# Wide attention in a new order: keys beside scores, values beside queries

## The chip, the cores and the metric

The kernel runs on one core of a Trainium2 chip. The metric is the time of one execution on the device in microseconds (us); for the kernel before, three runs gave a median of 1873.79 us (1873.24 to 1873.85). A core has five engines that follow programs of their own and meet at semaphores: TensorE (PE; its weight loads are shown apart, as PEld), VectorE (DVE), ScalarE (ACT), GpSimd (POOL) and SyncE (SP, which here starts DMAs).

## What is computed

The reference runs four layers over x, 8 batches of 256 tokens of width 128, each an attention over a context (8 batches of 512 tokens of width 96) followed by a feed-forward part, each with a layer norm before and a residual around it. The change touches the attentions of layers 2 and 3, which differ in the number of heads alone:

```python
def _L3_xattn_ref(hidden_states, encoder_hidden_states, Wq, Wk, Wv, Wo, bo):
    HEADS = 16                      # 8 in layer 2
    DIM_HEAD = 64
    ...
    q = hidden_states @ Wq
    k = encoder_hidden_states @ Wk
    v = encoder_hidden_states @ Wv
    ...
    scores = jnp.einsum('bhsd,bhkd->bhsk', q, k) * scale
    probs = jax.nn.softmax(scores, axis=-1)
    out = jnp.einsum('bhsk,bhkd->bhsd', probs, v)
    ...
    out = out @ Wo + bo
```

## The kernel before

The program is a row of stages, each with one instruction stream per engine, written by hand; the order in the source is the order on the engine, and semaphores join them. Both wide attentions come from one function, `wide_attention`, whose tiles are named l2a_... and l3a_... in the profile. Its work is cut into cycles of one batch b and one pair of heads c; C is the number of pairs, 4 in layer 2 and 8 in layer 3. With 8 batches there are 32 and 64 cycles.

A cycle holds work on three pairs at once. For its own pair, TensorE makes the scores (`scores`, L1370 on): for each of two query tiles and two heads a product of 128 queries with 512 keys, into four PSUM banks, the four units u = 0 to 3. Queries and keys are split into a high and a low part (q_hi, q_lo, k_hi, k_lo), so that three matmuls add up to one product. A head has 64 dimensions, so a score matmul uses a tile of 64 rows of TensorE's array, and the two heads stand in its two halves. VectorE takes the maxima (`maxima`), ScalarE the exponentials with their sums (`exps`), VectorE inverts the sums (`invert`, two units each), and GpSimd multiplies the probabilities by them (L1333, one instruction per unit, in place).

For the pair before (c - 1), TensorE transposes the four units (`turned`, four transposes each, into two banks in turn); VectorE copies units 0 and 2 out, ScalarE units 1 and 3 (both functions are called `keep_turned`). For the pair before that (c - 2), TensorE multiplies probabilities and values (`weighted`, 16 matmuls on column tiles of 64, into bank work[0]), and VectorE keeps the result (`keep_o`).

For the pair to come (c + 1), TensorE projects keys (`project_k`, three matmuls into work[1]), queries (`project_q`, three into work[0]) and half of the values of two pairs (`project_v`, six into work[1]). ScalarE takes out k_hi, q_hi and the values (`keep_k`, `keep_q`, `keep_v`), VectorE forms k_lo and q_lo (`k_low`, `q_low`). Since the banks are shared, `project_v` waits until k_lo is made, `project_q` until `keep_o` is done, `project_k` until the values before are kept, and the next `scores` wait for q_lo, k_lo and the exponentials of the same banks.

Two places of a batch are special. In cycle c = 1, TensorE ends with `joined`, the output projection of the batch before, once `keep_v` has freed work[1]; VectorE then adds it to the tokens (`update`). In cycle c = C - 2, GpSimd splits the next batch's context behind its four products (`split_ctx`: a copy, c_hi, c_lo), and in the batch's last cycle, c = C - 1, `project_k` is the first to use it and waits:

```python
                if c == 0:
                    e.wait_ge(m.c_lo_ready, b + 1)
```

GpSimd takes the products in the order of the units, with a wait for VectorE's inversion ahead of units 0 and 2:

```python
                for c in range(C):
                    for u in range(UNITS):
                        if u % 2 == 0:
                            e.wait_ge(m.rinv_ready, 2 * (C * b + c) + u // 2 + 1)
```

Of the kernel before, what the change touches and what calls it, by code (L numbers as in the profile page):

```python
# [126 lines left out]
def wait(e, sem, count):  # L127

    if not isinstance(count, int) or count > 0:
        e.wait_ge(sem, count)  # L130
# [1137 lines left out]
def wide_attention(nc, g, name, HEADS, z, wq, wk, wv, wo, bo):  # L1268
# [7 lines left out]
    with ExitStack() as scope:  # L1276
# [65 lines left out]
        def _(e):  # L1342
# [38 lines left out]
            def turned(b, c, u):  # L1381
                n = C * b + c
                e.wait_ge(m.prob_ready, UNITS * n + u + 1)
                wait(e, m.pT_kept_act if u % 2 else m.pT_kept_dve, 2 * n + u // 2)
                for t in range(KT):
                    last = e.transpose(tps[u % 2][:, t * P:(t + 1) * P], prob[slot(c, u)][:, t * P:(t + 1) * P], g.ident)  # L1386
                last.then_inc(m.turned, 1)
# [21 lines left out]
            def turn(b, more):  # L1409
                first = is_first(b)  # L1410
                for c in range(C):
                    n = C * b + c
                    ahead = c + 1 < C or more
                    nb, nc_ = b + (c + 1) // C, (c + 1) % C
                    scores(b, c)
                    if c >= 2 or not first:
                        if c == 2:
                            wait(e, m.x_updated, 2 * b - 1)
                        weighted(b + (c - 2) // C, (c - 2) % C)
                    if ahead:  # L1420
                        if c == 2:
                            wait(e, m.x_updated, 2 * b)
                        e.wait_ge(m.v_kept, n + 1)
                        project_k(nb, nc_)
                    turn_c = (b + (c - 1) // C, (c - 1) % C)
                    turns_here = c >= 1 or not first
                    if turns_here:
                        turned(*turn_c, 0)
                    if ahead:
                        wait(e, m.o_kept, n - 1)  # L1430
                        project_q(nb, nc_)
                    if turns_here:
                        turned(*turn_c, 1)
                        turned(*turn_c, 2)
                    if ahead:
                        e.wait_ge(m.k_lo_ready, n + 2)
                        project_v(nc_)
                    if turns_here:
                        turned(*turn_c, 3)
                    if c == 1 and not first:  # L1440
                        e.wait_ge(m.q_lo_ready, n + 2)
                        e.wait_ge(m.v_kept, n + 2)
                        joined(b - 1)
# [13 lines left out]
        @block.scalar  # L1457
        def _(e):
            def keep_q(n):
                e.wait_ge(m.q_projected, n + 1)  # L1460
                wait(e, m.scores_ready, 2 * n)
                e.activation(q_hi[:, :], work[0][:, 0:T], ACT.Copy, scale=SCALE).then_inc(m.q_hi_ready, 1)

            def keep_k(n):
                e.wait_ge(m.k_projected, n + 1)
                wait(e, m.scores_ready, 2 * n)
                e.activation(k_hi[:, :], work[1][:, :], ACT.Copy).then_inc(m.k_hi_ready, 1)

            def keep_v(n, c):
                e.wait_ge(m.v_projected, n + 1)  # L1470
                e.activation(v[:, c % 2 * 2:c % 2 * 2 + 2, c // 2 * 256:(c // 2 + 1) * 256],  # L1471
                             work[1][:, :].rearrange("p (t d) -> p t d", t=2), ACT.Copy).then_inc(m.v_kept, 1)

            def exps(b, c, u):
                n, at = C * b + c, slot(c, u)
                if u % 2 == 0:
                    e.wait_ge(m.max_ready, 2 * n + u // 2 + 1)
                wait(e, m.turned, UNITS * (n - 2) + u + 1)
                e.activation(prob[at][:, :], bank(u), ACT.Exp, bias=nmax[:, at:at + 1],  # L1479
                             accum_out=rsum[:, at:at + 1]).then_inc(m.exp_ready, 1)  # L1480

            def keep_turned(b, c, u):
                n = C * b + c
                e.wait_ge(m.turned, UNITS * n + u + 1)
                wait(e, m.o_ready, n - 1)
                e.activation(pT[c % 2][:, :, u % 2, u // 2 * P:u // 2 * P + P],  # L1486
                             tps[u % 2][:, :].rearrange("p (t q) -> p t q", q=P), ACT.Copy).then_inc(m.pT_kept_act, 1)

            def turn(b, more):
                first = is_first(b)  # L1490
                for c in range(C):
                    n = C * b + c
                    ahead = c + 1 < C or more
                    turn_c = (b + (c - 1) // C, (c - 1) % C)
                    turns_here = c >= 1 or not first
                    exps(b, c, 0)
                    exps(b, c, 1)
                    exps(b, c, 2)
                    if ahead:
                        keep_k(n + 1)  # L1500
                    exps(b, c, 3)
                    if ahead:
                        keep_q(n + 1)
                    if turns_here:
                        keep_turned(*turn_c, 1)
                    if ahead:
                        keep_v(n + 1, (c + 1) % C)
                    if turns_here:
                        keep_turned(*turn_c, 3)

            keep_q(0)
            keep_k(0)
            keep_v(0, 0)
            turns(e, turn)
            keep_turned(B - 1, C - 1, 1)
            keep_turned(B - 1, C - 1, 3)

        @block.vector
        def _(e):
# [37 lines left out]
            def turn(b, more):  # L1557
                first = is_first(b)
                for c in range(C):
                    n = C * b + c  # L1560
                    ahead = c + 1 < C or more
                    turn_c = (b + (c - 1) // C, (c - 1) % C)
                    turns_here = c >= 1 or not first
                    maxima(b, c, 0)
                    maxima(b, c, 1)
                    if c >= 2 or not first:
                        keep_o(b + (c - 2) // C, (c - 2) % C)
                    invert(b, c, 0)
                    if turns_here:
                        keep_turned(*turn_c, 0)  # L1570
                    if ahead:
                        k_low(n + 1)
                    invert(b, c, 1)
                    if ahead:
                        q_low(n + 1)
                    if turns_here:
                        keep_turned(*turn_c, 2)
                    if c == 1 and not first:
                        update(b - 1)

# [1681 lines left out]
```

## Time and profile before

| What | Value |
|---|---|
| Median of three runs | 1873.79 us |
| Profiled execution | 1871.88 us |
| Its span, first to last instruction | 1870.1 us |
| TensorE busy | 1557.4 us, 83% |
| VectorE, ScalarE, GpSimd busy | 1045.2, 950.9, 590.6 us |
| First to last scores of l2a | 785.8 to 1049 us |
| First to last scores of l3a | 1241.7 to 1762 us |

The span is the stretch that the trace covers; all times below are counted from its start. A busy share is a mean over all stages and does not say what bounds one of them; for that the rows of a single cycle are read in order of time. Matmuls are pipelined: the shown duration of one reaches beyond the start of the next, so the starts are what is counted. A row such as "x4" merges neighbours of one kind. What stands in brackets behind a row is how long the engine was idle before it, and who ended that.

### The profile page before, as it was taken

To read this page: it belongs to the slowest core of one execution; us is meant where nothing else is said; L and a number is where in the kernel's file an instruction comes from. 1 tells how busy PE (TensorE), PEld (TensorE's weight loads), DVE (VectorE), ACT (ScalarE), POOL (GpSimd) and SP (SyncE) were. 2 spreads that over 40 slices of the span, in tenths; PEclk is the share of its full clock that TensorE was granted. 3 is DMA by queue.
4 is the path that set the end of the run, shared out by engine and by line. 5 is a ranking of instruction groups with operands and counts; after the bars stand their busy time and mean duration, and the time that the engine had idled before them with its cause. 6 is when DMAs were issued, how large, how long until landed. Compare 5 with 4: busy or idle time off the path is not lost. (4 is left out here: it accounts for less than half of the span.)

```text
span 1870.1 us, 31276 instructions
## 1 busy us (share of the span) xinstructions
PE 1557.4 (83%) x10048; PEld 1095.1 (59%) x10055; DVE 1045.2 (56%) x2397; ACT 950.9 (51%) x2019; POOL 590.6 (32%) x584
## 2 busy tenths in 40 slices
PE   3999974797267629599999779859999999999968
PEld 2555534696135317477777547647777777777646
DVE  3666636336557561566656556666666666666520
ACT  2887851332456444266656343236666656666510
POOL 3333312000000010355555320055455545545400
PEclk8999995898579858699999989969999999999955
DMA  5200000000000002000000000000000000000010
GB/s 154 72 0 0 1 1 0 1 1 23 1 0 0 0 23 68 1 1 0 0 0 0 1 0 1 1 1 1 1 1 0 0 0 0 0 0 1 1 40 28
DMA packets 28724, 19.85 MB, mean 11 GB/s; under 512 B 9121, under 2 KB 25701, under 8 KB 28646
## 3 DMA queue, kind: packets, MB, share of 16 engines
q1 hardware_dynamic: 26342, 17.82, 3.4%
q10 hardware_dynamic: 2304, 1.05, 0.2%
q8 instruction: 42, 0.69, 0.2%
q14 instruction: 36, 0.29, 0.1%
HBM read 17.81 MB, written 1.05 MB: 10 GB/s over the span
## 5 line engine op out<-in xcount | busy, mean ns | idle before, releaser
L1333 POOL TENSOR_TENSOR l3a_prob<-l3a_prob,l3a_rinv 128x512 f32<-128x512 f32 x256 | 260.8, 1040 | 249.7 <-DVE l3a_rinv L1538 244.2
L1479 ACT ACTIVATE l3a_prob<-l3a_scores_ps,l3a_nmax 128x512 f32<-128x512 f32 x256 | 173.2, 683 | 137.9 <-DVE l3a_nmax L1532 137.9
L1532 DVE TENSOR_REDUCE l3a_nmax<-l3a_scores_ps 128x2 f32<-128x1024 f32 x128 | 150.9, 1220 | 87.6 <-PE l3a_scores_ps L1377 87.5
L1333 POOL TENSOR_TENSOR l2a_prob<-l2a_prob,l2a_rinv 128x512 f32<-128x512 f32 x128 | 130.3, 1040 | 123.6 <-DVE l2a_rinv L1538 122.3
L746 ACT ACTIVATE l0a_prob<-l0a_scores_ps,l0a_k_scale 128x1024 f32<-128x1024 f32 x128 | 142.4, 1114 | 37.7 <-PE l0a_pv_ps L640 35.0
L1386 PE MATMUL l3a_turned_ps<-const,l3a_prob 128*128 128x128 f32 x1024 | 156.4, 276 | 3.0 <-DVE l3a_probT L1544 0.9
L1386 PEld LDWEIGHTS l3a_turned_ps<-const,l3a_prob 128*128 128x128 f32 x1024 | 118.5, 141 | 26.7 <-DVE l3a_probT L1544 11.9
L1397 PE MATMUL l3a_work_ps<-l3a_probT,l3a_v 128*64 128x256 f32 x1024 | 124.7, 386 | 1.6 <-ACT l3a_probT L1486 0.9
L1479 ACT ACTIVATE l2a_prob<-l2a_scores_ps,l2a_nmax 128x512 f32<-128x512 f32 x128 | 86.6, 683 | 73.7 <-DVE l2a_nmax L1532 73.7
L1544 DVE COPY l3a_probT<-l3a_turned_ps 128x512 f32<-128x512 f32 x128 | 87.8, 686 | 56.5 <-PE l3a_turned_ps L1386 56.4
L1397 PEld LDWEIGHTS l3a_work_ps<-l3a_probT,l3a_v 128*64 128x64 f32 x1024 | 68.4, 137 | 51.7 <-issue 23.5
L1532 DVE TENSOR_REDUCE l2a_nmax<-l2a_scores_ps 128x2 f32<-128x1024 f32 x64 | 75.6, 1220 | 41.1 <-PE l2a_scores_ps L1377 41.0
L626 PE MATMUL l0a_scores_ps<-l0a_qS,l0a_kS 128*128 128x512 f32 x256 | 91.6, 440 | 0.2
L640 PE MATMUL l0a_pv_ps<-l0a_prob,l0a_v 128*32 128x256 f32 x1024 | 81.7, 391 | 0.8 <-ACT l0a_prob L746 0.8
L289 POOL TENSOR_TENSOR l1f_front_all_rstd<-l1f_front_all_var_eps,neg_half 128x8 f32<-128x8 f32 x4 | 6.7, 1676 | 236.8 <-DVE l1f_front_all_var_eps L261 236.8
L1386 PE MATMUL l2a_turned_ps<-const,l2a_prob 128*128 128x128 f32 x512 | 78.0, 276 | 2.3 <-DVE l2a_probT L1544 0.9
L1486 ACT ACTIVATE l3a_probT<-l3a_turned_ps 128x512 f32<-128x512 f32 x128 | 76.9, 601 | 4.8 <-PE l3a_turned_ps L1386 4.8
L1172 ACT ACTIVATE l0f_experts_hidden<-l0f_experts_hidden_ps,vectors 128x512 f32<-128x512 f32 x64 | 43.0, 687 | 59.6 <-PE l0f_experts_hidden_ps L1133 59.5
L1386 PEld LDWEIGHTS l2a_turned_ps<-const,l2a_prob 128*128 128x128 f32 x512 | 58.8, 141 | 14.8 <-DVE l2a_probT L1544 6.5
L1196 DVE SCALAR_TENSOR_TENSOR l0f_experts_acc<-l0f_experts_y_ps,l0f_experts_gate_chunk,l0f_experts_acc 128x128 f32<-128x128 f32 x112 | 31.5, 344 | 59.7 <-PE l0f_experts_y_ps L1149 59.7
L1397 PE MATMUL l2a_work_ps<-l2a_probT,l2a_v 128*64 128x256 f32 x512 | 62.3, 386 | 1.6 <-ACT l2a_probT L1486 0.9
L1471 ACT ACTIVATE l3a_v<-l3a_work_ps 128x512 f32<-128x512 f32 x64 | 38.2, 597 | 48.8 <-PE l3a_work_ps L1364 48.8
(597 smaller groups left out, 3860.6 us busy)
## 6 DMA issues: line engine op xcount, KB each, us to landing
l1f_w<-in_L_ffn_w SPq DMA_DIRECT2D x16, 256.0 KB, 2.9
ctx_rows<-in_ctx SPq DMA_DIRECT2D x1, 1536.0 KB, 6.8
w_l_w<-in_L_ffn_W SPq DMA_DIRECT2D x1, 1024.0 KB
l3f_experts_w<-in_L_ffn_W SPq DMA_DIRECT2D x16, 64.0 KB, 1.8
l3f_experts_w<-in_L_ffn_W ACTq DMA_DIRECT2D x16, 64.0 KB, 2.0
out_x<-x_tokens SPq DMA_DIRECT2D x1, 1024.0 KB, 4.5
w_l_wq<-in_L_xattn_Wq SPq DMA_DIRECT2D x1, 512.0 KB
w_l_wo<-in_L_xattn_Wo SPq DMA_DIRECT2D x1, 512.0 KB
```

Of the source, the lines that this page charges most:

```text
L626: last = e.matmul(sc[n % 2][:, half * 512:half * 512 + 512], kS[:, grp, t * P:(t + 1) * P], qS[:, grp, 2 * half:2 * half + 2, :], start=Tr ...
L640: last = e.matmul(pvps[grp % 2][32 * j:32 * j + 32, 0:T], v[:, t, GH * grp + j, :], prob[n % 2][:, j * T:(j + 1) * T], start=t == 0, stop= ...
L746: e.activation(prob[n % 2][:, :], sc[n % 2][:, :], ACT.Exp, scale=kscale[:, n % KT:n % KT + 1]).then_inc(m.prob_ready, 1)
L1172: e.activation(h[x % 4][:, f, :], hps[n % (2 * FT)][:, :], ACT.Gelu, bias=g.l0_b1[:, n:n + 1]).then_inc(m.act_ready, 1)
L1333: e.tensor_tensor(prob[n][:, :], prob[n][:, :], bcast(rinv[:, n:n + 1], [P, S]), ALU.mult).then_inc(m.prob_ready, 1)
L1386: last = e.transpose(tps[u % 2][:, t * P:(t + 1) * P], prob[slot(c, u)][:, t * P:(t + 1) * P], g.ident)
L1397: last = e.matmul(work[0][HD * h:HD * h + HD, 0:T], v[:, t, head], pT[c % 2][:, t, h, :], start=t == 0, stop=t == KT - 1, tile_position=(0 ...
L1471: e.activation(v[:, c % 2 * 2:c % 2 * 2 + 2, c // 2 * 256:(c // 2 + 1) * 256], work[1][:, :].rearrange("p (t d) -> p t d", t=2), ACT.Copy) ...
L1479: e.activation(prob[at][:, :], bank(u), ACT.Exp, bias=nmax[:, at:at + 1], accum_out=rsum[:, at:at + 1]).then_inc(m.exp_ready, 1)
L1486: e.activation(pT[c % 2][:, :, u % 2, u // 2 * P:u // 2 * P + P], tps[u % 2][:, :].rearrange("p (t q) -> p t q", q=P), ACT.Copy).then_inc( ...
L1532: e.tensor_reduce(nmax[:, at:at + 2], sps[:, i * 1024:(i + 1) * 1024].rearrange("p (h k) -> p h k", h=2), AX.X, ALU.max, negate=True).then ...
L1544: e.tensor_copy(pT[c % 2][:, :, u % 2, u // 2 * P:u // 2 * P + P], tps[u % 2][:, :].rearrange("p (t q) -> p t q", q=P)).then_inc(m.pT_kept ...
```

## The change

It reorders the calls in the three turn functions of TensorE, ScalarE and VectorE. GpSimd's part and all instructions, waits and buffers stay. The lines behind it have numbers two lower.

```diff
@@ TensorE
                     scores(b, c)
-                    if c >= 2 or not first:
-                        if c == 2:
-                            wait(e, m.x_updated, 2 * b - 1)
-                        weighted(b + (c - 2) // C, (c - 2) % C)
                     if ahead:
                         if c == 2:
                             wait(e, m.x_updated, 2 * b)
                         e.wait_ge(m.v_kept, n + 1)
                         project_k(nb, nc_)
+                    if c >= 2 or not first:
+                        if c == 2:
+                            wait(e, m.x_updated, 2 * b - 1)
+                        weighted(b + (c - 2) // C, (c - 2) % C)
                     if turns_here:
                         turned(*turn_c, 0)
+                        turned(*turn_c, 1)
                     if ahead:
                         wait(e, m.o_kept, n - 1)
                         project_q(nb, nc_)
-                    if turns_here:
-                        turned(*turn_c, 1)
-                        turned(*turn_c, 2)
-                    if ahead:
                         e.wait_ge(m.k_lo_ready, n + 2)
                         project_v(nc_)
                     if turns_here:
+                        turned(*turn_c, 2)
                         turned(*turn_c, 3)
@@ ScalarE
                     exps(b, c, 0)
+                    if ahead:
+                        keep_k(n + 1)
                     exps(b, c, 1)
                     exps(b, c, 2)
-                    if ahead:
-                        keep_k(n + 1)
-                    exps(b, c, 3)
+                    if turns_here:
+                        keep_turned(*turn_c, 1)
                     if ahead:
                         keep_q(n + 1)
-                    if turns_here:
-                        keep_turned(*turn_c, 1)
+                    exps(b, c, 3)
                     if ahead:
                         keep_v(n + 1, (c + 1) % C)
@@ VectorE
                     maxima(b, c, 1)
+                    if ahead:
+                        k_low(n + 1)
                     if c >= 2 or not first:
                         keep_o(b + (c - 2) // C, (c - 2) % C)
                     invert(b, c, 0)
                     if turns_here:
                         keep_turned(*turn_c, 0)
                     if ahead:
-                        k_low(n + 1)
-                    invert(b, c, 1)
-                    if ahead:
                         q_low(n + 1)
                     if turns_here:
                         keep_turned(*turn_c, 2)
+                    invert(b, c, 1)
```

TensorE in a cycle of l3a before, from the last scores to the first matmul of the values (L1397 is `weighted`, L1353 to L1355 the keys, L1386 the transposes, L1345 to L1347 the queries, L1362 the values):

```order
L1377 MATMUL l3a_scores_ps<-l3a_k_hi,l3a_q_lo 128x512 x2
L1397 MATMUL l3a_work_ps<-l3a_probT,l3a_v 64x256 x8
L1353 MATMUL l3a_work_ps<-l3a_c_hi,l3h_wk_hi 128x512
L1354 MATMUL l3a_work_ps<-l3a_c_hi,l3h_wk_lo 128x512
L1355 MATMUL l3a_work_ps<-l3a_c_lo,l3h_wk_hi 128x512
L1386 MATMUL l3a_turned_ps<-const,l3a_prob 128x128 x4
L1345 MATMUL l3a_work_ps<-l3h_z_hi,l3h_wq_hi 128x256
L1346 MATMUL l3a_work_ps<-l3h_z_hi,l3h_wq_lo 128x256
L1347 MATMUL l3a_work_ps<-l3h_z_lo,l3h_wq_hi 128x256
L1386 MATMUL l3a_turned_ps<-const,l3a_prob 128x128 x8
L1362 MATMUL l3a_work_ps<-l3h_wv_hi,l3a_c_hi 128x256
```

The same place now:

```order
L1377 MATMUL l3a_scores_ps<-l3a_k_hi,l3a_q_lo 128x512 x2
L1353 MATMUL l3a_work_ps<-l3a_c_hi,l3h_wk_hi 128x512
L1354 MATMUL l3a_work_ps<-l3a_c_hi,l3h_wk_lo 128x512
L1355 MATMUL l3a_work_ps<-l3a_c_lo,l3h_wk_hi 128x512
L1397 MATMUL l3a_work_ps<-l3a_probT,l3a_v 64x256 x8
L1386 MATMUL l3a_turned_ps<-const,l3a_prob 128x128 x8
L1345 MATMUL l3a_work_ps<-l3h_z_hi,l3h_wq_hi 128x256
L1346 MATMUL l3a_work_ps<-l3h_z_hi,l3h_wq_lo 128x256
L1347 MATMUL l3a_work_ps<-l3h_z_lo,l3h_wq_hi 128x256
L1362 MATMUL l3a_work_ps<-l3h_wv_hi,l3a_c_hi 128x256
```

The keys moved ahead of `weighted`, the transposes of unit 1 ahead of the queries, and the transposes of unit 2 behind the values.

VectorE in one cycle of l3a before, from the maxima to the copy of unit 2 (L1549 is `keep_o`, L1538 `invert`, L1544 `keep_turned`, L1527 `k_low`, L1522 `q_low`):

```order
L1532 TENSOR_REDUCE l3a_nmax<-l3a_scores_ps 128x2 x2
L1549 COPY l3a_oT<-l3a_work_ps 128x256
L1538 RECIPROCAL l3a_rinv<-l3a_rsum 128x2
L1544 COPY l3a_probT<-l3a_turned_ps 128x4x128
L1527 TENSOR_TENSOR l3a_k_lo<-l3a_work_ps,l3a_k_hi 128x512
L1538 RECIPROCAL l3a_rinv<-l3a_rsum 128x2
L1522 SCALAR_TENSOR_TENSOR l3a_q_lo<-l3a_work_ps,l3a_q_hi 128x256
L1544 COPY l3a_probT<-l3a_turned_ps 128x4x128
```

The same cycle now:

```order
L1530 TENSOR_REDUCE l3a_nmax<-l3a_scores_ps 128x2 x2
L1525 TENSOR_TENSOR l3a_k_lo<-l3a_work_ps,l3a_k_hi 128x512
L1547 COPY l3a_oT<-l3a_work_ps 128x256
L1536 RECIPROCAL l3a_rinv<-l3a_rsum 128x2
L1542 COPY l3a_probT<-l3a_turned_ps 128x4x128
L1520 SCALAR_TENSOR_TENSOR l3a_q_lo<-l3a_work_ps,l3a_q_hi 128x256
L1542 COPY l3a_probT<-l3a_turned_ps 128x4x128
L1536 RECIPROCAL l3a_rinv<-l3a_rsum 128x2
```

`k_low` moved ahead to stand behind the maxima, and the second inversion moved to the end of the cycle, behind the copy of unit 2.

ScalarE in one cycle of l3a before, from `keep_k` (L1467) to the copy of unit 3 (L1479 are the exponentials, L1462 `keep_q`, L1486 `keep_turned`, L1471 `keep_v`):

```order
L1467 ACTIVATE l3a_k_hi<-l3a_work_ps 128x512
L1479 ACTIVATE l3a_prob,l3a_rsum<-l3a_scores_ps,l3a_nmax 128x512
L1462 ACTIVATE l3a_q_hi<-l3a_work_ps 128x256
L1486 ACTIVATE l3a_probT<-l3a_turned_ps 128x4x128
L1471 ACTIVATE l3a_v<-l3a_work_ps 128x2x256
L1486 ACTIVATE l3a_probT<-l3a_turned_ps 128x4x128
```

The same stretch now:

```order
L1465 ACTIVATE l3a_k_hi<-l3a_work_ps 128x512
L1477 ACTIVATE l3a_prob,l3a_rsum<-l3a_scores_ps,l3a_nmax 128x512 x2
L1484 ACTIVATE l3a_probT<-l3a_turned_ps 128x4x128
L1460 ACTIVATE l3a_q_hi<-l3a_work_ps 128x256
L1477 ACTIVATE l3a_prob,l3a_rsum<-l3a_scores_ps,l3a_nmax 128x512
L1469 ACTIVATE l3a_v<-l3a_work_ps 128x2x256
L1484 ACTIVATE l3a_probT<-l3a_turned_ps 128x4x128
```

`keep_k` now has one exponential ahead of it instead of three, and the copy of unit 1 and `keep_q` stand ahead of the last exponential.

## Rows read from the trace of the kernel before

**Rows 1.** Timeline, TensorE, an ordinary cycle of l3a: start us, us, what.

```profile
1472.24 0.50 PE L1377 MATMUL l3a_scores_ps<-l3a_k_hi,l3a_q_hi 64*128 64x512 f32 x2
...
1473.82 1.95 PE L1397 MATMUL l3a_work_ps<-l3a_probT,l3a_v 128*64 128x256 f32 x16
1475.70 0.50 PE L1353 MATMUL l3a_work_ps<-l3a_c_hi,l3h_wk_hi 96*128 96x512 f32 x1
...
1476.49 0.60 PE L1386 MATMUL l3a_turned_ps<-const,l3a_prob 128*128 128x128 f32 x4
...
1477.29 1.25 PE L1386 MATMUL l3a_turned_ps<-const,l3a_prob 128*128 128x128 f32 x8
1478.48 0.39 PE L1362 MATMUL l3a_work_ps<-l3h_wv_hi,l3a_c_hi 96*128 96x256 f32 x1
...
1479.30 0.60 PE L1386 MATMUL l3a_turned_ps<-const,l3a_prob 128*128 128x128 f32 x4
1479.83 0.50 PE L1377 MATMUL l3a_scores_ps<-l3a_k_hi,l3a_q_hi 64*128 64x512 f32 x2
```

**Rows 2.** Timeline, weight loads (PEld) of the same cycle, the two that waited.

```profile
1477.88 0.42 PEld L1386 LDWEIGHTS l3a_turned_ps<-const,l3a_prob 128*128 128x128 f32 x4 [0.23 <-DVE l3a_probT L1544]
1478.48 0.19 PEld L1362 LDWEIGHTS l3a_work_ps<-l3h_wv_hi,l3a_c_hi 96*128 96x128 f32 x1 [0.17 <-DVE l3a_k_lo L1527]
```

**Rows 3.** Timeline, TensorE, first cycle of l3a: last scores, then keys.

```profile
1244.01 0.45 PE L1377 MATMUL l3a_scores_ps<-l3a_k_hi,l3a_q_lo 64*128 64x512 f32 x2
1244.39 0.50 PE L1353 MATMUL l3a_work_ps<-l3a_c_hi,l3h_wk_hi 96*128 96x512 f32 x1
```

**Rows 4.** Timeline, ScalarE, the ordinary cycle: fourth exponential, keep_q, copy of unit 1.

```profile
1477.27 0.68 ACT L1479 ACTIVATE l3a_prob<-l3a_scores_ps,l3a_nmax 128x512 f32<-128x512 f32 x1
...
1477.93 0.39 ACT L1462 ACTIVATE l3a_q_hi<-l3a_work_ps 128x256 fp32r<-128x256 f32 x1
1478.20 0.61 ACT L1486 ACTIVATE l3a_probT<-l3a_turned_ps 128x512 f32<-128x512 f32 x1
```

**Rows 5.** Timeline, VectorE: the ordinary cycle, then a last-but-one cycle's second inversion.

```profile
1477.13 0.69 DVE L1544 COPY l3a_probT<-l3a_turned_ps 128x512 f32<-128x512 f32 x1 [0.82 <-PE l3a_turned_ps L1386]
1477.74 0.68 DVE L1527 TENSOR_TENSOR l3a_k_lo<-l3a_work_ps,l3a_k_hi 128x512 fp32r<-128x512 f32 x1
...
1493.53 0.15 DVE L1538 RECIPROCAL l3a_rinv<-l3a_rsum 128x2 f32<-128x2 f32 x1
```

**Rows 6.** Timeline, GpSimd, the end of a context split, in a last cycle.

```profile
1497.63 1.26 POOL L1325 TENSOR_TENSOR l3a_c_lo<-l3a_cT,l3a_c_hi 96x512 fp32r<-96x512 f32 x1
```

**Rows 7.** Timeline, TensorE, that last cycle of a batch in l3a.

```profile
1495.01 0.50 PE L1377 MATMUL l3a_scores_ps<-l3a_k_hi,l3a_q_hi 64*128 64x512 f32 x2
...
1498.95 0.50 PE L1353 MATMUL l3a_work_ps<-l3a_c_hi,l3h_wk_hi 96*128 96x512 f32 x1 [0.41 <-POOL l3a_c_lo L1325]
...
1503.08 0.50 PE L1377 MATMUL l3a_scores_ps<-l3a_k_hi,l3a_q_hi 64*128 64x512 f32 x2
```

**Rows 8.** Timeline, TensorE, the keys in a last cycle of l2a.

```profile
846.23 0.50 PE L1353 MATMUL l2a_work_ps<-l2a_c_hi,l2h_wk_hi 96*128 96x512 f32 x1 [0.40 <-POOL l2a_c_lo L1325]
```

**Rows 9.** Timeline, TensorE, a cycle of l3a with the output projection (L1406).

```profile
1510.74 0.49 PE L1377 MATMUL l3a_scores_ps<-l3a_k_hi,l3a_q_hi 64*128 64x512 f32 x2
...
1518.78 2.02 PE L1406 MATMUL l3a_work_ps<-w_l_wo,l3a_oT 128*128 128x128 f32 x16 [0.29 <-issue]
...
1523.54 0.50 PE L1377 MATMUL l3a_scores_ps<-l3a_k_hi,l3a_q_hi 64*128 64x512 f32 x2
```

**Rows 10.** Timeline, ScalarE, keep_v in that cycle.

```profile
1518.08 0.60 ACT L1471 ACTIVATE l3a_v<-l3a_work_ps 128x512 f32<-128x512 f32 x1 [0.77 <-PE l3a_work_ps L1364]
```

**Rows 11.** Windows, in l2f: us, engines' busy time (instructions), granted clock (PEclk), DMA.

```profile
1113.50:1117.80 4.30, 4.27 (x32) 4.08 (x32) 2.07 (x3) 2.30 (x4) 0.00 (x0) 0.50 0.00 0
1117.80:1121.50 3.70, 0.00 (x0) 0.00 (x0) 1.99 (x3) 1.24 (x3) 0.00 (x0) 0.96 0.00 0
1121.60:1124.60 3.00, 3.00 (x7) 2.41 (x8) 0.03 (x1) 1.38 (x3) 0.00 (x0) 0.50 0.00 0
```

More of the change, by code:

```diff
@@ L1414, in turn @@
                     nb, nc_ = b + (c + 1) // C, (c + 1) % C
+                    turn_c = (b + (c - 1) // C, (c - 1) % C)
+                    turns_here = c >= 1 or not first
                     scores(b, c)
-                    if c >= 2 or not first:
-                        if c == 2:
-                            wait(e, m.x_updated, 2 * b - 1)
-                        weighted(b + (c - 2) // C, (c - 2) % C)
                     if ahead:
@@ L1424, in turn @@
                         project_k(nb, nc_)
-                    turn_c = (b + (c - 1) // C, (c - 1) % C)
-                    turns_here = c >= 1 or not first
+                    if c >= 2 or not first:
+                        if c == 2:
+                            wait(e, m.x_updated, 2 * b - 1)
+                        weighted(b + (c - 2) // C, (c - 2) % C)
                     if turns_here:
                         turned(*turn_c, 0)
+                        turned(*turn_c, 1)
                     if ahead:
```

## The prediction

> **What bounds the kernel now.** The change touches one function, wide_attention, which runs twice: with 4 head pairs per batch (l2a) and with 8 (l3a), over 8 batches, so 32 + 64 = 96 cycles of one head pair. I read first TensorE's rows of one ordinary cycle [rows 1]: scores, weighted, keys, transposes of unit 0, queries, transposes of units 1 and 2, values, transposes of unit 3, and the next scores 7.59 us after the first. In that list TensorE's work follows without a break except at two places, which its weight loads show [rows 2]: 0.23 us for VectorE's copy of the transposed probabilities and 0.17 us for VectorE's k_lo, 0.40 us together. So TensorE bounds an ordinary cycle, and 7.19 us of the 7.59 are its own work. Two kinds of cycle are longer. The last cycle of a batch takes 8.07 us, because its key projection is the first of the next batch and waits 0.41 us for GpSimd's c_lo [rows 7]; l2a shows the same wait, 0.40 us [rows 8]. The second cycle of a batch holds the output projection of the batch before and takes 12.80 us in l3a [rows 9]. There are 7 of each in either stage (8 batches have 7 seams), 28 in all. Of the other 68 I leave six at the two stages' ends as they are (no full set of neighbours); 62 are ordinary.
>
> **The ordinary cycle, part by part.** No instruction is added or removed; the order is new on three engines. Sizes from [rows 1]: scores with the seam behind them 1.58, weighted with its seam 1.88, keys 0.79. A transpose costs 0.11 (four show 0.60 with a last one of 0.27, the spacing is (0.60 - 0.27)/3), so four cost 0.44; queries 0.80 - 0.44 = 0.36; the six value matmuls, as wide as the queries', 0.72. The last four transposes take 0.53 up to the next scores, so the seam there is 0.09.
> What goes: both waits. Values now start 4.0 us behind the keys where it was 2.8, and k_lo is made right behind the maxima; units 0 and 1 use different banks, so the copy of unit 0 has the time of queries and values before unit 2 needs its bank. That removes 0.40.
> What comes: keys now stand between scores (two row tiles of 64) and weighted (two column tiles of 64), so there is one more seam between forms of matmul. The trace has scores followed by keys once, in the first cycle of l3a: 0.38 from the last scores to the keys [rows 3], against 0.79/3 = 0.26 between keys. I take 0.12; the smallest seam above is 0.09, the whole 0.38 is the upper end.
> Sum: 7.59 - 0.40 + 0.12 = 7.31. Laid out in the new order: keys at 1.58, weighted at 1.58 + 0.79 + 0.12 = 2.49, transposes 0 and 1 at 4.37, queries 5.25, values 5.61, transposes 2 and 3 at 6.33, next scores at 6.33 + 0.88 + 0.09 = 7.30.
> Does anything else become late in it? The queries' last matmul lands at about 5.8; ScalarE is then copying unit 1 (its transposes end near 5.4, the copy is 0.61 [rows 4]), and keep_q takes 0.39 more: q_hi at 6.4. VectorE's q_low on half of k_lo's columns costs less than k_lo's 0.68 [rows 5], so q_lo stands before 7.1 and the next scores need it at 7.30. That cover is thin, 0.2 to 0.4 us; the fourth exponential (0.68 behind keep_q) is needed only by the second half of the scores. GpSimd's product for units 2 and 3 is needed a whole cycle later. Gain 0.28 per ordinary cycle: 62 x 0.28 = 17.4 us off.
>
> The Trainium skill, "TensorEngine Tiling (Array Packing)", section Key Properties, says that a change of tiling mode drains TensorE; this speaks against the change, whose order has four such changes per cycle instead of three, where grouping by like work would suggest a saving. The trace agrees with the rule (0.09 to 0.12 us a seam, as above). By the other reading the ordinary cycle would be 7.19 and the sum below 62 x 0.12 = 7 us lower.
>
> **The cycle with the output projection.** Its join starts when keep_v is done: in before ScalarE's copy of the values starts at 1518.08, takes 0.60 [rows 10], and the join starts at 1518.78, 8.04 us into the cycle [rows 9]. In the new order keep_v follows the fourth exponential: keep_q starts near 5.95 and gives way after 0.27, the exponential holds ScalarE 0.66 [rows 4], the copy 0.60, and 0.10 to the join: 7.6. That is 0.44 earlier: 14 x 0.44 = 6.2 us off.
>
> **The last cycle of a batch.** Here the change costs. GpSimd splits the next batch's context (copy, c_hi, c_lo) behind the four products of the batch's last but one cycle, and products 2 and 3 wait for VectorE's second inversion. In before that inversion starts at 1493.53 [rows 5], c_lo is written from 1497.63 to 1498.89 [rows 6] and keys start at 1498.95 [rows 7]: 5.42 us from inversion to keys, none of which the change touches. But the change puts the second inversion last in VectorE's cycle, behind the copy of unit 2, and unit 2's transposes behind the values. Transposes from 6.33 take 0.60, the copy follows 0.04 behind them (1476.49 + 0.60 to 1477.13 [rows 1, 5]) and holds VectorE for 0.61: inversion at 7.58. Keys then start at 7.58 + 5.42 = 13.00, which is 5.70 us into the last cycle, where TensorE wants them at 1.58. And now weighted, the transposes and everything else of TensorE's cycle stand behind them, exps 1 to 3 behind keep_k on ScalarE, keep_o, the first inversion and both copies behind k_low on VectorE: nothing fills the hole. The stall is 5.70 - 1.58 = 4.12, the cycle 7.30 + 4.12 = 11.42 against 8.07 now, 3.35 more: 14 x 3.35 = 46.9 us. Ends: these are GpSimd's own durations, and only the inversion's place can move; 0.3 either way is 4 us.
>
> **The clock.** TensorE then idles about 4.1 us in an otherwise full-speed stretch. The nearest rows: after 3.70 us without a matmul the next 3.00 us ran with 0.50 granted, 1.2 GHz, and so did 4.30 us just before [rows 11]. Work at half clock loses half its time: 1.5 to 2.15 us a seam. I take 1.5, since around the seam TensorE is dense on both sides and there it was not; 14 x 1.5 = 21 us. Lower end zero (the clock holds), upper end 30.
>
> **Sum.** -17.4 - 6.2 + 46.9 + 21 = +44.3 us. The profiled execution took 1871.88 us with a span of 1870.1, which lies 1.9 below the median 1873.79 of the runs; on the median the forecast is 1918.
>
> **Rivals.**
> (a) The clock holds at the seams. Everything else as above: +23.3, 1897. Against it, the hole is longer than the one of 3.70 us that was followed by half clock.
> (b) No gain in ordinary cycles: q_lo, whose cover is 0.2 to 0.4 us, comes late, or the new seam costs its upper end. Then 96 cycles stay at 7.59, last cycles become 7.59 + 4.12 = 11.71, 3.64 more: 51 + 21 = +72, 1946.
> (c) Faster: the context is split in time, and the last cycle is ordinary too. Then it falls from 8.07 to 7.30, 14 x 0.77 = 10.8 off, with the 17.4 and 6.2 a time of 1839. It decides at GpSimd's split: without loss of clock the change breaks even where the last cycle is 8.07 + 23.6/14 = 9.76, so keys at 4.04, so the inversion at 5.9 instead of 7.58. The transposes of unit 2 stand behind the values, which end at 6.33, so I see no way to that.
> (d) Neither: the inversion is early enough to bring keys at 4.0, for a time within 0.2%. Same objection.
>
> **How the numbers follow.** Forecast 1918 with chance 0.65, (a) 1897 with 0.16, (b) 1946 with 0.12, (c) 0.05, (d) 0.02. The range is that of the forecast and (a): below, 1897 less 4 us for an earlier inversion, 1893; above, the forecast with the clock's upper end (+9) and half of the ordinary gain lost (+9), 1936. What is left out is (c), (d) and most of (b). A measurement of this kernel tells about 0.2%, 3.7 us, from no change. Faster 0.05, same 0.02, slower 0.93.
>
> **What would show it.** In the changed trace: ordinary cycles of 7.3 us with no VectorE wait at the transposes and values; keys right behind scores with a seam of 0.3 to 0.4; in each of 14 last cycles a wait of about 4 us of TensorE at its first key projection, released by GpSimd's c_lo, and cycles of 11.4 to 13; granted clock 0.50 for some 3 us behind each; the second inversion at 7.6 in its cycle. It is wrong if c_lo lands before TensorE asks, if ordinary cycles keep 7.59, or if those waits stand with the clock still at 1.00.

## The result and the profile after

The changed kernel takes 1922.29 us (median; 1921.03 to 1924.0), the kernel before 1873.91 us beside it: a ratio of 1.0258 (95% interval 1.0245 to 1.0271; brackets behind the ratios below are such intervals), slower by 48.4 us. The forecast was 1918 within 1893 to 1936.

| | before | after |
|---|---|---|
| median of the runs, us | 1873.91 | 1922.29 |
| profiled execution, us (span) | 1871.88 (1870.1) | 1921.06 (1919.3) |
| mean granted TensorE clock | 0.887 | 0.871 |
| first to last scores of l2a, us | 262.7 | 292.9 |
| first to last scores of l3a, us | 519.2 | 541.1 |
| ordinary cycle, l3a (l2a), us | 7.60 (7.64) | 7.33 (7.33) |
| cycle with the output projection, l3a (l2a) | 12.79 (11.01) | 12.38 (10.59) |
| last cycle of a batch, mean of 14 | 8.07 | 13.65 |

The cycle rows are means over the trace, from one cycle's first scores to the next one's. Two kinds of cycle became shorter and one much longer. The stages ahead of l2a, whose code is the same, took 3.2 us less in this execution. That is a spread between executions: in the ten traces of this case the first scores of l2a start at 782.5 to 787.7 us.

An ordinary cycle after, timeline of TensorE (start, duration, what), to be read against [rows 1]:

```profile
1522.84 0.50 PE L1377 MATMUL l3a_scores_ps<-l3a_k_hi,l3a_q_hi 64*128 64x512 f32 x2
...
1523.87 0.39 PE L1377 MATMUL l3a_scores_ps<-l3a_k_lo,l3a_q_hi 64*128 64x512 f32 x2
1524.10 0.39 PE L1377 MATMUL l3a_scores_ps<-l3a_k_hi,l3a_q_lo 64*128 64x512 f32 x2
1524.42 0.50 PE L1353 MATMUL l3a_work_ps<-l3a_c_hi,l3h_wk_hi 96*128 96x512 f32 x1
...
1525.32 1.95 PE L1397 MATMUL l3a_work_ps<-l3a_probT,l3a_v 128*64 128x256 f32 x16
1527.19 1.09 PE L1386 MATMUL l3a_turned_ps<-const,l3a_prob 128*128 128x128 f32 x8
1528.04 0.36 PE L1345 MATMUL l3a_work_ps<-l3h_z_hi,l3h_wq_hi 128*128 x1
1528.24 0.28 PE L1346 MATMUL l3a_work_ps<-l3h_z_hi,l3h_wq_lo 128*128 x1
1528.36 0.28 PE L1347 MATMUL l3a_work_ps<-l3h_z_lo,l3h_wq_hi 128*128 x1
1528.48 0.28 PE L1362 MATMUL l3a_work_ps<-l3h_wv_hi,l3a_c_hi 96*128 96x256 f32 x1
...
1529.20 1.04 PE L1386 MATMUL l3a_turned_ps<-const,l3a_prob 128*128 128x128 f32 x8
1530.17 0.50 PE L1377 MATMUL l3a_scores_ps<-l3a_k_hi,l3a_q_hi 64*128 64x512 f32 x2
```

Next scores stand 7.33 us after the first (7.59 in [rows 1]); keys at 1.58, weighted at 2.48, transposes at 4.35 and 6.36.

The very next cycle is the last of its batch, to be read against [rows 7] (the bracket is the wait ahead of an instruction and its releaser):

```profile
1531.43 0.39 PE L1377 MATMUL l3a_scores_ps<-l3a_k_hi,l3a_q_lo 64*128 64x512 f32 x2
1535.86 0.80 PE L1353 MATMUL l3a_work_ps<-l3a_c_hi,l3h_wk_hi 96*128 96x512 f32 x1 [4.04 <-POOL l3a_c_lo L1325]
...
1537.44 3.68 PE L1397 MATMUL l3a_work_ps<-l3a_probT,l3a_v 128*64 128x256 f32 x16
1541.05 1.52 PE L1386 MATMUL l3a_turned_ps<-const,l3a_prob 128*128 128x128 f32 x8
...
1544.46 0.50 PE L1377 MATMUL l3a_scores_ps<-l3a_k_hi,l3a_q_hi 64*128 64x512 f32 x2
```

TensorE asks for the keys behind the scores and waits 4.04 us for c_lo, where [rows 7] has 0.41; keys start 5.69 us into the cycle. Weighted then takes 3.68 where the ordinary cycle shows 1.95, and the cycle is 14.29 us long.

Who is late, on VectorE and GpSimd (their times are on the same axis; the last cycle starts at 1530.17):

```profile
1529.84 0.69 DVE L1542 COPY l3a_probT<-l3a_turned_ps 128x512 f32<-128x512 f32 x1 [0.19 <-PE l3a_turned_ps L1386]
1530.45 0.15 DVE L1536 RECIPROCAL l3a_rinv<-l3a_rsum 128x2 f32<-128x2 f32 x1
```

```profile
1527.88 2.04 POOL L1333 TENSOR_TENSOR l3a_prob<-l3a_prob,l3a_rinv 128x512 f32<-128x512 f32 x2 [2.50 <-DVE l3a_rinv L1536]
1530.68 2.04 POOL L1333 TENSOR_TENSOR l3a_prob<-l3a_prob,l3a_rinv 128x512 f32<-128x512 f32 x2 [0.76 <-DVE l3a_rinv L1536]
1532.66 0.61 POOL L1320 COPY l3a_cT<-ctxT 96x512 f32 x1
1533.43 1.04 POOL L1323 TENSOR_TENSOR l3a_c_hi<-l3a_cT,ones 96x512 fp32r<-96x512 f32 x1 [0.16 <-POOL l3a_cT L1320]
1534.55 1.26 POOL L1325 TENSOR_TENSOR l3a_c_lo<-l3a_cT,l3a_c_hi 96x512 fp32r<-96x512 f32 x1
```

The second inversion starts at 1530.45, 7.61 us into its cycle and behind the copy of unit 2; GpSimd waits 0.76 us for it, makes two products and only then splits the context. From inversion to keys it is 5.41 us, as it was 5.42 between [rows 5] and [rows 7].

TensorE's clock there, in windows (stretch, its length, busy time and instructions of TensorE, its weight loads, VectorE, ScalarE and GpSimd, then the granted clock, DMA share and GB/s):

```profile
1531.80:1535.20 3.40, 0.02 (x2) 0.00 (x0) 1.73 (x2) 0.78 (x2) 3.16 (x4) 0.99 0.00 0
1535.30:1541.90 6.60, 6.04 (x23) 3.41 (x24) 1.19 (x3) 1.94 (x5) 0.66 (x2) 0.50 0.00 0
1542.00:1545.00 3.00, 3.00 (x26) 2.77 (x26) 1.88 (x4) 2.38 (x6) 1.81 (x3) 1.00 0.00 0
```

The granted clock falls to 0.50 (1.2 GHz) at 1535.16, while TensorE still waits, stays there for 6.8 us, to 1541.99, and is 1.00 (2.4 GHz) again behind that. Between the batches there are 7 seams in either stage, 14 in all. In seven of them the low stretch was half as long, as in this one, where it is 3.4 us from 1466.89 on:

```profile
1467.00:1470.20 3.20, 3.20 (x14) 1.49 (x14) 0.69 (x1) 1.94 (x5) 0.00 (x0) 0.50 0.00 0
1470.40:1474.00 3.60, 3.60 (x33) 3.05 (x31) 2.17 (x5) 2.06 (x6) 2.04 (x2) 1.00 0.00 0
```

The last cycle around these two rows is 13.05 us long, so last cycles come in two sizes: seven of 13.02 to 13.13 and seven of 13.70 to 14.55.

### The profile page after: what moved, and what is told of

Its sections match the earlier page's. It is cut to its first block and busy times, and to the rows that moved or that the text cites. A ratio compares the mean times of both kernels' runs of the same rounds, so it can differ in the third digit from the quotient of the medians.

```text
span 1919.3 us, 31295 instructions
## 1 busy us (share of the span) xinstructions
PE 1561.2 (81%) x10055; PEld 1097.1 (57%) x10055; DVE 1068.3 (56%) x2397; ACT 945.7 (49%) x2019; POOL 590.9 (31%) x584
## 5 line engine op out<-in xcount | busy, mean ns | idle before, releaser
L1386 PE MATMUL l3a_turned_ps<-const,l3a_prob 128*128 128x128 f32 x1024 | 137.7, 278 | 0.9 <-DVE l3a_probT L1542 0.9
L1397 PE MATMUL l3a_work_ps<-l3a_probT,l3a_v 128*64 128x256 f32 x1024 | 135.0, 409 | 1.6 <-ACT l3a_probT L1484 0.9
L1386 PEld LDWEIGHTS l3a_turned_ps<-const,l3a_prob 128*128 128x128 f32 x1024 | 113.8, 142 | 27.0 <-issue 26.5
L1397 PEld LDWEIGHTS l3a_work_ps<-l3a_probT,l3a_v 128*64 128x64 f32 x1024 | 72.5, 145 | 58.9 <-issue 33.5
L1397 PE MATMUL l2a_work_ps<-l2a_probT,l2a_v 128*64 128x256 f32 x512 | 73.3, 436 | 1.6 <-ACT l2a_probT L1484 0.9
L1525 DVE TENSOR_TENSOR l3a_k_lo<-l3a_work_ps,l3a_k_hi 128x512 fp32r<-128x512 f32 x64 | 44.3, 692 | 51.1 <-ACT l3a_k_hi L1465 51.1
L1386 PE MATMUL l2a_turned_ps<-const,l2a_prob 128*128 128x128 f32 x512 | 69.8, 280 | 0.9 <-DVE l2a_probT L1542 0.9
L1386 PEld LDWEIGHTS l2a_turned_ps<-const,l2a_prob 128*128 128x128 f32 x512 | 57.7, 143 | 15.2 <-issue 14.6
```

The source lines that it names most:

```text
L1397: last = e.matmul(work[0][HD * h:HD * h + HD, 0:T], v[:, t, head], pT[c % 2][:, t, h, :], start=t == 0, stop=t == KT - 1, tile_position=(0 ...
L1525: e.tensor_tensor(k_lo[:, :], work[1][:, :], k_hi[:, :], ALU.subtract).then_inc(m.k_lo_ready, 1)
```

## The experiments

The theory: the second inversion, moved to the end of VectorE's cycle, delays GpSimd's split of the next context; TensorE, which now wants the keys early, stands for 4 us at each of 14 batch seams (this wait is called the hole below), and loses its clock by that. The rivals: the time is in the new order itself (seams, ordinary cycles); the clock has no part in it; or one half of the move (keys beside scores, values beside queries) does it alone. Diffs are against the changed kernel unless said otherwise.

**fill_hole: the hole stays, TensorE is kept busy in it.** Sixteen extra matmuls of 512 columns, whose output is overwritten by the keys, run ahead of the last cycle's keys:

```
                         e.wait_ge(m.v_kept, n + 1)
+                        if c == C - 1:
+                            for _ in range(16):
+                                e.matmul(work[1][:, :], wq_hi[:, 0:P], z_hi[:, 0:S], start=True, stop=True)
                         project_k(nb, nc_)
```

> The changed kernel with 16 matmuls of 512 columns added to TensorE in the last cycle of each batch, ahead of the wait for c_lo (queries' weights times z_hi, into the bank that the keys overwrite; their result is not used). At 0.23 us each they fill 3.7 of the 4.04 us in which TensorE waits there. Theory (the idle stretch costs the clock, apart from the wait itself): the granted clock stays at 1.00, c_lo lands where it did, and the last cycles fall from 13.05 or 14.3 us to about 11.4: 14 x 2.24 = 31 us less than the changed kernel, 1891. Rival (the work behind the wait is slow for want of fed buffers, the clock only follows): last cycles stay at 13 to 14.3, the time within 4 us of 1922.

Measured 1891.12 us, 1.0096 [1.008, 1.0111] of before: 31 us off the changed kernel by adding work. TensorE in one last cycle (first scores at 1505.49), and its window:

```profile
1507.08 3.91 PE L1424 MATMUL l3a_work_ps<-l3h_z_hi,l3h_wq_hi 128*128 128x512 f32 x16
1511.21 0.50 PE L1353 MATMUL l3a_work_ps<-l3a_c_hi,l3h_wk_hi 96*128 96x512 f32 x1 [0.22 <-POOL l3a_c_lo L1325]
...
1516.96 0.50 PE L1377 MATMUL l3a_scores_ps<-l3a_k_hi,l3a_q_hi 64*128 64x512 f32 x2
```

```profile
1511.10:1517.00 5.90, 5.79 (x46) 4.40 (x46) 2.67 (x6) 3.82 (x10) 2.09 (x3) 1.00 0.00 0
```

Keys start at 5.72, within 0.03 us of where they were, so c_lo comes as late as before; but the clock is 1.00 behind it, and the 14 last cycles are 11.39 to 11.47 us, mean 11.45, against 13.65. 14 x 2.20 = 31 us: the clock's part, separated from the wait's.

**split_middle: the split two products earlier.** GpSimd's turn:

```
                     for u in range(UNITS):
+                        if u == 2 and c == C - 2 and more:
+                            split_ctx(b + 1)
                         ...
-                    if c == C - 2 and more:
-                        split_ctx(b + 1)
```

> The changed kernel with GpSimd's context split moved from behind its four products to between the second and the third, in the last but one cycle of each batch; all else as changed. Theory (GpSimd's place of the split makes the wait): the first two products end near 7.05 in that cycle, copy, c_hi and c_lo follow with 3.15 us, so keys start about 2.9 into the last cycle instead of 5.7, 1.3 us later than TensorE wants them; last cycles of 8.65 us with the clock at 1.00, for 1922.3 - 14 x (13.66 - 8.65) = 1852 us, below the kernel before. Rival (ScalarE and VectorE, whose queues now stand behind keep_k and k_low, make the last cycle long): the last cycles stay above 11 us and the time above 1890.

Measured 1851.16 us, 0.988 [0.9865, 0.9896]. Keys at 2.90 in the last cycle, a hole of 1.3 us, last cycles of 8.61 to 8.65 and the clock at 1.00 behind them. The order on TensorE, ScalarE and VectorE is that of the changed kernel, to the instruction; only GpSimd's differs, and the loss is gone.

**split_early: earlier still.** The copy of the context is taken ahead of the cycle's products and the split behind the first:

```
+                    if c == C - 2 and more:
+                        take_ctx(b + 1)
                     for u in range(UNITS):
+                        if u == 1 and c == C - 2 and more:
+                            split_ctx(b + 1)
                         ...
-                    if c == C - 2 and more:
-                        split_ctx(b + 1)
```

> The changed kernel with the context's copy ahead of GpSimd's products and c_hi and c_lo between the first and the second product of the last but one cycle. c_hi must wait for the batch's last values, which land near 6.5 in that cycle; c_hi and c_lo then take 2.4 us and the keys can start at about 1.65 in the last cycle, where TensorE asks for them at 1.58. Theory: no wait is left, last cycles are 7.4 us like the others, the clock stays at 1.00: 1922.3 - 14 x (13.66 - 7.4) = 1835 us, 2.1% below the kernel before. Rival (the products 2 to 4, which come 2 to 3 us later, now hold up the transposes of the last cycle): last cycles above 9 us, the time above 1857.

Measured 1836.77 us, 0.9797 [0.9784, 0.981]: 2.0% faster than before, 4.4% faster than the changed kernel. GpSimd in the last but one cycle of a batch, then TensorE's scores, keys and next scores in the last:

```profile
1471.30 1.04 POOL L1339 TENSOR_TENSOR l3a_prob<-l3a_prob,l3a_rinv 128x512 f32<-128x512 f32 x1 [1.95 <-DVE l3a_rinv L1541]
1472.85 1.04 POOL L1325 TENSOR_TENSOR l3a_c_hi<-l3a_cT,ones 96x512 fp32r<-96x512 f32 x1 [0.50 <-PE l3a_work_ps L1369]
1473.96 1.29 POOL L1327 TENSOR_TENSOR l3a_c_lo<-l3a_cT,l3a_c_hi 96x512 fp32r<-96x512 f32 x1
1475.21 3.04 POOL L1339 TENSOR_TENSOR l3a_prob<-l3a_prob,l3a_rinv 128x512 f32<-128x512 f32 x3
```

```profile
1473.57 0.49 PE L1382 MATMUL l3a_scores_ps<-l3a_k_hi,l3a_q_hi 64*128 64x512 f32 x2
...
1475.31 0.50 PE L1358 MATMUL l3a_work_ps<-l3a_c_hi,l3h_wk_hi 96*128 96x512 f32 x1
...
1481.05 0.49 PE L1382 MATMUL l3a_scores_ps<-l3a_k_hi,l3a_q_hi 64*128 64x512 f32 x2
```

The split now lies in GpSimd's idle time between the products, c_lo ends at 1475.25 and keys start at 1475.31, 1.74 into the cycle, 0.16 later than in an ordinary one; the last cycle is 7.48 us (mean of 14: 7.50). Three products follow later than before and nobody waits for them within that cycle.

**before_split_middle: the same move of the split in the kernel before.**

> The kernel before, with GpSimd's context split between its second and third product in the last but one cycle of each batch. In the old order the keys start 3.46 into a cycle and c_lo would land at about 2.1 into the last one, so the wait of 0.41 us is gone and last cycles take 7.6 us. Theory: 14 x 0.47 = 6.6 us less, 1867. Rival (the later third and fourth product hold up the transposes): no gain, 1874 or more. Beside the changed order with an early split this tells what the new order alone is worth.

Measured 1865.92 us, 0.9961 [0.9947, 0.9976]. Last cycles of 7.58 to 7.60 and no wait: the kernel before could lose 8 us by it and no more. What the new order is worth when the split does not hold it up is therefore 1865.9 - 1836.8 = 29 us, and this is the gain that the change carried and did not bring. In the two traces it is 29.4 us from the first to the last scores of l2a and l3a, 4.6 of it in the first two cycles of the stages, whose length also varies between runs of one order.

**weighted_first: in the last cycle alone the old place of weighted.**

```
                     scores(b, c)
+                    if c == C - 1:
+                        weighted(b + (c - 2) // C, (c - 2) % C)
                     ...
-                    if c >= 2 or not first:
+                    if c < C - 1 and (c >= 2 or not first):
```

> The changed kernel with the old order of keys and weighted in the last cycle of each batch alone: weighted, which needs nothing of the split, stands ahead of the wait. The hole shrinks from 4.04 to about 2.2 us. Theory without loss of clock at this length: last cycles of 9.5 us, the time 1922.3 - 14 x (13.66 - 9.5) = 1864. Theory with the clock lost here too, as behind every idle stretch over 2 us in the trace of before: some 2 us more in each, 1893. Rival (the place of the keys is not what costs): no change from 1922.

Measured 1895.86 us, 1.0118 [1.01, 1.0137]. The hole shrank to 2.16 us as expected, but last cycles at full clock were 10.5 to 10.7 us, not 9.5. Rows of one of them (10.74 us), TensorE, ScalarE and VectorE:

```profile
1382.23 0.50 PE L1353 MATMUL l3a_work_ps<-l3a_c_hi,l3h_wk_hi 96*128 96x512 f32 x1 [2.16 <-POOL l3a_c_lo L1325]
...
1385.13 0.38 PE L1345 MATMUL l3a_work_ps<-l3h_z_hi,l3h_wq_hi 128*128 x1 [1.06 <-DVE l3a_oT L1549]
```

```profile
1383.31 0.60 ACT L1467 ACTIVATE l3a_k_hi<-l3a_work_ps 128x512 fp32r<-128x512 f32 x1 [3.65 <-PE l3a_work_ps L1355]
```

```profile
1383.94 0.69 DVE L1527 TENSOR_TENSOR l3a_k_lo<-l3a_work_ps,l3a_k_hi 128x512 fp32r<-128x512 f32 x1 [4.05 <-ACT l3a_k_hi L1467]
1384.55 0.41 DVE L1549 COPY l3a_oT<-l3a_work_ps 128x256 f32<-128x256 f32 x1
```

VectorE's keep_o, whose data the weighted matmuls had finished at 1380.1, stood in its queue behind k_low, which waited for keep_k, which waited for the keys; the queries wait 1.06 us for it. In 11 of the 14 last cycles the clock fell too (11.3 or 12.5 us), 5.8 to 7.2 us into the cycle; this second wait, which starts at 7.5 where the clock holds, came later and can't have caused it. So covering the hole on one engine is not enough: the late keys hold the queues of two others.

**keys_only: keys beside scores, queries and values in the old order.** TensorE's transposes and values, ScalarE's fourth exponential and VectorE's second inversion go back to their old places (the diff of the last):

```
                         keep_turned(*turn_c, 0)
+                    invert(b, c, 1)
                     ...
-                    invert(b, c, 1)
```

> One half of the change: keys beside scores (with keep_k behind the first exponential and k_low behind the maxima), the transposes, queries and values in the old order, the second inversion ahead of q_low as before. Theory: ordinary cycles lose the wait for k_lo (0.17) but keep most of that for the copy of unit 0 and get the seam of 0.12: 7.5 us; the inversion near 5.75 puts the keys about 3.7 into the last cycle, a hole of 2.1 us there, last cycles 9.6 us with the clock held or about 11.7 with it lost; time about 1886 or 1915. Rival (the late inversion is the whole cost): the last cycles stay near 8.1 and the time is 1865 to 1874.

Measured 1936.91 us, 1.0337 [1.0316, 1.0357], further off than either expectation. The second inversion was back at 5.66 in its cycle, as expected, but keys came at 4.68 into the last cycle, not 3.7, and all 14 last cycles lost clock (12.2 to 13.5 us). GpSimd and TensorE (the last but one cycle starts at 1532.53, the last at 1540.08):

```profile
1537.59 4.04 POOL L1333 TENSOR_TENSOR l3a_prob<-l3a_prob,l3a_rinv 128x512 f32<-128x512 f32 x4 [3.51 <-DVE l3a_rinv L1538]
```

```profile
1544.77 0.80 PE L1353 MATMUL l3a_work_ps<-l3a_c_hi,l3h_wk_hi 96*128 96x512 f32 x1 [3.03 <-POOL l3a_c_lo L1325]
```

Four products in one row, without a wait for the second inversion: they begin at 5.06, when the *first* inversion is done, which the change also moved (behind k_low). The queue of four products then sets the split. My expectation had let the split follow inversion 2 alone; its floor is the queue behind inversion 1. Ordinary cycles were 7.57 (expected 7.5); what they still wait for is keep_o, now behind k_low, 0.18 us ahead of the queries.

**values_only: values beside queries, keys behind weighted again.** Keys and weighted on TensorE, keep_k on ScalarE and k_low on VectorE go back to their old places.

> The other half: queries beside values (transposes 0 and 1 ahead, 2 and 3 behind, ScalarE's copy of unit 1 and keep_q ahead of the last exponential, the second inversion last on VectorE), keys behind weighted as before. Theory: values now follow the keys by 2.0 us of other work as before, but k_low, behind the copy of unit 0, makes them wait some 0.7 us: ordinary cycles of 7.9 us, so no gain without the keys' earlier place; the inversion near 8.2 puts the keys 5.7 into the last cycle where they are wanted at 3.5, last cycles of about 10.2 us or 12.3 with the clock lost: 1925 or 1955. Rival (either half alone carries the gain): ordinary cycles of 7.2 to 7.3 us, the time below 1910.

Measured 1934.43 us, 1.0324 [1.0303, 1.0344], between the two expectations. TensorE, an ordinary and a last cycle:

```profile
1535.08 0.39 PE L1362 MATMUL l3a_work_ps<-l3h_wv_hi,l3a_c_hi 96*128 96x256 f32 x1 [0.59 <-DVE l3a_k_lo L1525]
...
1542.55 0.68 PE L1353 MATMUL l3a_work_ps<-l3a_c_hi,l3h_wk_hi 96*128 96x512 f32 x1 [2.15 <-POOL l3a_c_lo L1325]
```

Here values, moved ahead of the transposes of unit 2, wait 0.59 us for k_lo in every ordinary cycle (8.04 us, expected 7.9), and last cycles are 10.24 to 10.29 with the clock held and 11.2 to 11.3 in the 3 of 14 that lost it. So neither half alone is a gain: values can stand beside queries only if the keys were moved ahead, and this is why the ordinary cycle falls below both halves' 7.57 and 8.04 when both are done.

**inversion_earlier: the second inversion ahead of the copy of unit 2.**

```
                         q_low(n + 1)
+                    invert(b, c, 1)
                     if turns_here:
                         keep_turned(*turn_c, 2)
-                    invert(b, c, 1)
```

> The changed kernel with the second inversion one place earlier on VectorE, ahead of the copy of unit 2. The fourth exponential's sum is there at 7.02 us in the cycle, so the inversion comes at about 7.1 instead of 7.6. Theory (5.4 us from this inversion to the keys): keys at 5.2 in the last cycle, 0.5 earlier, last cycles 0.5 us shorter in the part at full clock, ordinary cycles unchanged: 14 x 0.5 = 7 us, 1915. Rival (what holds GpSimd's split is its own queue or the values, not the inversion): the keys stay at 5.69, the time at 1922.

Measured 1908.72 us, 1.0186 [1.0166, 1.0207]. VectorE, then TensorE (cycles start at 1512.69 and 1520.02):

```profile
1519.76 0.17 DVE L1536 RECIPROCAL l3a_rinv<-l3a_rsum 128x2 f32<-128x2 f32 x1 [0.24 <-ACT l3a_prob L1477]
```

```profile
1525.18 0.80 PE L1353 MATMUL l3a_work_ps<-l3a_c_hi,l3h_wk_hi 96*128 96x512 f32 x1 [3.50 <-POOL l3a_c_lo L1325]
```

The inversion comes 0.54 us earlier (7.07) and the keys 0.53 (5.16, expected 5.2): 5.42 us from one to the other once more. That is 7 us of the 13.6 gained. By the cycles some 4 more are the clock's, whose low stretch was the long one in 3 of the 14 seams where it had been 7, and 2 lie in the first two cycles of the stages, which vary between runs.

## Why the prediction was right

**The ordinary cycle: right.** Forecast 7.31, measured 7.33 in both stages; keys at 1.58 (1.58), weighted at 2.48 (2.49), transposes at 4.35 and 6.36 (4.37 and 6.33). Two sizes were off and nearly cancel: eight transposes take 0.85 us (0.88) and the queries 0.44 (0.36). Both waits of [rows 2] are gone. From the start of the last scores to the keys it is 0.32 us (1524.10 to 1524.42) against 0.23 between scores (1523.87 to 1524.10), a step of 0.09 as between scores and weighted before; the step that came is the one between keys and weighted, where keys to weighted is 0.90 us (1524.42 to 1525.32) against 0.79 for the keys in [rows 1]: 0.11, taken at 0.12. That it is the change of tiling which costs this, as the prediction takes it, isn't shown apart: the queries behind the transposes also show 0.20 and then 0.12 us from start to start (1528.04, 1528.24, 1528.36), with no such change between them. The cover of q_lo held: next scores do not wait, and q_lo ends 0.5 us ahead of them. Over 15 cycles of l2a and 47 of l3a the gain is 17.3 us, forecast 17.4.

**The cycle with the output projection: right.** The join starts 7.62 us into its cycle (forecast 7.6, before 8.04), and the cycle is 0.41 us shorter in l3a and 0.42 in l2a, forecast 0.44: 5.8 us against 6.2.

**The wait in the last cycle: right.** Inversion at 7.61 (7.58), keys at 5.69 (5.70), the wait 4.04 (4.12). The length of the cycle without loss of clock can't be read from the changed kernel, whose clock fell every time; fill_hole shows it, 11.45 against 11.42. That is 14 x 3.38 = 47.4 us, forecast 46.9. The list of waits leads to the same sum from the other side (waiting instruction and its line, releaser; us in total, times, longest):

```profile
PE l2a_work_ps L1353 <- POOL l2a_c_lo L1325: 30.4, 8, 4.0
PE l3a_work_ps L1353 <- POOL l3a_c_lo L1325: 30.4, 8, 4.0
```

Seven of the eight in each row are the seams; the eighth is a stage's start. The 14 waits of 4.04 are 56.6 us; less the 14 of 0.40 that the kernel before had, and less 14 times 0.26 by which the rest of the cycle is shorter, 47 us are left.

**The clock: right in kind, too small.** It fell at all 14 seams, which decides against rival (a). The term was 1.5 us a seam: of the two low stretches in [rows 11], 3.00 and 4.30 us, I took the shorter for all seams, because TensorE is dense around them. That reason did not hold. In half of the seams the low stretch lasted 6.8 us and cost 2.8 on the mean (14.25 - 11.45), in the others 3.4 and 1.6. The mean, by fill_hole, is 13.65 - 11.45 = 2.20, so 31 us where 21 stood, just past the upper end of 30. Of the signs named beforehand, a clock of 0.50 for some 3 us and cycles up to 13 us come near to these other seven only.

**The sum.** -17.3 - 5.8 + 47.4 + 31 = +55 us by cycles. From the scores of l2a and l3a it is 52.1 (30.2 and 21.9), since the first two cycles of the stages, which the prediction left as they were, took 2.9 us less. Between the two profiled executions it is 49.2, with the 3.2 us of the stages ahead, and +48.4 between the medians. That the forecast's +44.3 came nearer than its terms is luck: these differences, which it did not foresee, lie against the clock's missing 10.

**The rivals.** (b) falls with the ordinary cycle at 7.33. (c) asked for the split in time, and (d) for keys at 4.0; the transposes of unit 2 behind the values excluded both, as the prediction says. Its break-even, an inversion at 5.9 for keys at 4.04, was too kind: with the inversion at 5.66 keys_only had its keys at 4.68, held by the queue of four products. The price of (c), 1839, is near what split_early took, 1836.8, once GpSimd's split was freed from the second inversion: the mechanism was priced rightly, and the missing piece was one queue. Whether an order with fewer changes between forms of matmul would do better wasn't tried.

## What to carry to other kernels

Price a new order on the rare cycles (batch seams, first and last) as well as on the ordinary one: 14 cycles that lost 78 us outweighed 62 that gained 17, because GpSimd, busy for 31% of the span, makes something that only those cycles ask for early. For such a feeder look at both what releases it and what stands ahead in its queue; moving its work into its own idle time (here between two products) can turn a loss of 2.6% into a gain of 2.0%. And count a hole in TensorE's work twice where it is as long as here (3.0 to 4.0 us): for its length, and for the slower clock that comes with it.

## What was not expected of the hardware

Whether the clock falls depends on the hole, though not on that alone. No seam lost clock at a hole of 1.3 us (split_middle). At 2.16 us 3 of 14 did in values_only, but 11 of 14 in weighted_first; what makes this difference stays open, since the second wait of weighted_first came after the fall. All 14 did at 3.03 us (keys_only), 3.50 (inversion_earlier) and 4.04 (changed kernel). A cycle that lost it lost about 1.0 us in values_only, and at 4.04 either 1.6 or some 2.8 us.

How long the clock stayed low goes with what TensorE was doing when it fell. In the 42 seams of keys_only, inversion_earlier and the changed kernel it stayed at 0.50 for 6.8 us in 18, and in all of them it had fallen while TensorE still stood in the hole; it stayed there for 3.4 us in 24, and in 23 of them it had fallen after the keys had begun (in the last, 0.09 us before). In weighted_first it is otherwise: four of its eleven low stretches were 6.8 us although the clock fell 1.1 to 1.5 us behind the start of the keys, shortly ahead of the second wait. Why it falls early at one seam and late at the next these runs don't show.

Keeping TensorE busy with matmuls whose result nobody reads gave the clock back in all 14 seams (fill_hole), and the keys came only 0.03 us later for it.
